# One-hot products read in pairs of elements, three batches normalised on GpSimd, and the half bias accumulated ahead of the gathers of groups 12 to 19

**Profile.** The page is one execution under the profiler, slowest core; times in us unless marked ns, Lnnn a source line. Parts: engine busy times, 40 slices in busy tenths (PEclk is TensorE's granted clock), DMA queues, the critical chain, the costliest instruction groups (busy, mean ns, idle before and its releaser), DMA issues.

```text
span 2306.3 us, 57423 instructions
## 1 busy us (share of the span) xinstructions
PE 2157.5 (94%) x22505; PEld 1863.6 (81%) x22505; DVE 1340.6 (58%) x3124; ACT 999.6 (43%) x2134; POOL 1111.1 (48%) x869
## 2 busy tenths in 40 slices
PE   5999988899999998999999999849999999999998
PEld 4389977789999997677777777639999999999997
DVE  7475544445555553578788877745555555555553
ACT  5433433334444432445555655524343444444442
POOL 3337556664445443222344543464777654444443
PEclk8599988999999999999999999969999999999999
DMA  9724555554444334112112121223444443434332
GB/s 358 269 49 100 108 109 102 102 112 98 89 96 92 95 65 90 50 39 76 40 59 73 62 76 41 95 89 91 99 92 102 89 103 85 101 87 99 88 80 33
DMA packets 145765, 218.10 MB, mean 95 GB/s; under 512 B 41216, under 2 KB 120848, under 8 KB 138384
## 3 DMA queue, kind: packets, MB, share of 16 engines
q0 software_dynamic: 56448, 77.08, 20.3%
q1 hardware_dynamic: 88432, 137.75, 17.7%
q10 hardware_dynamic: 704, 0.70, 0.1%
HBM read 145.14 MB, written 80.22 MB: 98 GB/s over the span
## 4 chain that ended last, share of the span: by engine, by line
PE 52%; DVE 4%; issue 2%; ACT 1%; POOL 0%; DMA 0%; POOLq 0%; DVEq 0%; ACTq 0%
PE bank L800 16%; PE bank L782 16%; PE bank L894 10%; PE bank L982 3%; PE bank L1015 2%; PE bank L950 1%; PE bank L769 1%; PE bank L1000 1%; PE bank L965 1%; PE bank L1054 1%; PE bank L912 1%; ACT xn_r L1243 0%; DVE aw L2116 0%; DVE lnr_mv L1624 0%; DVE yg L2202 0%
## 5 line engine op out<-in xcount | busy, mean ns | idle before, releaser
L1310 ACT ACTIVATE h<-bank 128x512 f32<-128x512 f32 x512 | 306.1, 598 | 860.1 <-PE bank L782 858.9
L2013 DVE CAST hh<-h 128x512 fp32r<-128x512 f32 x512 | 244.1, 477 | 693.0 <-ACT h L1310 692.5
L800 PE MATMUL bank<-w2h,hh 128*128 128x256 f32 x2048 | 582.2, 284 | 3.4 <-ACT yb L1329 3.1
L800 PE MATMUL bank<-w2l,hh 128*128 128x256 f32 x2048 | 575.9, 281 | 0.0
L800 PE MATMUL bank<-w2h,hl 128*128 128x256 f32 x2048 | 575.5, 281 | 0.0
L800 PEld LDWEIGHTS bank<-w2h,hh 128*128 128x128 f32 x2048 | 388.0, 189 | 46.5 <-ACT yb L1329 3.6
L800 PEld LDWEIGHTS bank<-w2h,hl 128*128 128x128 f32 x2048 | 387.0, 189 | 41.9
L800 PEld LDWEIGHTS bank<-w2l,hh 128*128 128x128 f32 x2048 | 387.9, 189 | 39.5
L782 PE MATMUL bank<-xh,w1h 128*128 128x512 f32 x1024 | 406.9, 397 | 1.7 <-DVE xl L2000 1.7
L782 PE MATMUL bank<-xh,w1l 128*128 128x512 f32 x1024 | 405.6, 396 | 0.0
L782 PE MATMUL bank<-xl,w1h 128*128 128x512 f32 x1024 | 405.3, 396 | 0.0
(11 more groups left out here) (263 smaller groups left out, 3102.0 us busy)
## 6 DMA issues: line engine op xcount, KB each, us to landing
stg<-in_L_ffn_w SPq DMA_DIRECT2D x64, 1024.0 KB, 5.7
xb<-acc SPq DMA_DIRECT2D x9, 1024.0 KB, 7.8
xa<-in_L_attn_x SPq DMA_DIRECT2D x8, 1024.0 KB, 14.7
acc<-xa SPq DMA_DIRECT2D x8, 1024.0 KB, 7.2
acc<-half_bias POOLq DMA_DIRECT2D x8, 1024.0 KB, 8.7
xn_rows<-xn_r SPq DMA_DIRECT2D x8, 1024.0 KB, 4.4
xr<-acc SPq DMA_DIRECT2D x7, 1024.0 KB, 5.4
out_rows<-xr SPq DMA_DIRECT2D x7, 1024.0 KB, 5.2
```

The costliest lines, as they stand in the source:

```text
L800: product = pe.matmul(tile_sum(j, t, end), a[:, fj, t * P:(t + 1) * P], c[:, fj, :], start=(fj == 0 and i == 0 and (end or t % 2 == 0)), s ...
L1310: act.activation(h32[fj % 2][:], bank[fj % 2][:], ACT.Gelu_apprx_tanh).then_inc(f.gelu, 1)
L2013: dve.tensor_copy(hh[:, fj, :], h32[fj % 2][:]).then_inc(f.hh, 1)
```

**Timings so far.**

| what | value |
|---|---|
| time, median of 3 runs (lowest to highest) | 2305.15 us (2299.73 to 2306.68) |
| the profiled execution's own time; its span | 2308.14 us; 2306.3 us |
| TensorE matmul busy | 2157.5 us, 94% of the span |
| VectorE, ScalarE, GpSimd busy | 58%, 43%, 48% |
| mean granted TensorE clock | 0.958 |
| chain that ended last | TensorE 52%, VectorE 4%, issue 2%, ScalarE 1% |
| GpSimd's adds to `acc` (L553), gathers (L517), scatters (L451) | 1.63, 1.10, 1.11 us each |
| accumulating bias transfers (`acc<-half_bias`) | 8 of 1024 KB, median 8.7 us to landing |

**Reference program.**

```python
x = x + 0.5 * ffn(layernorm(x), router_w, w1, w2, bias)
x = x + attention(layernorm(x), ...)
x = x + 0.5 * ffn(layernorm(x), router_w, w1, w2, bias)

def ffn(x, router_w, w1, w2, bias):
    scores = softmax(x @ router_w)
    weights, experts = top_k(scores, 2)
    out = 0
    for k in range(2):                     # first choice, second choice
        # rows sorted by expert, the first 1024 rows of each expert kept
        y = scatter_rows(gelu(gather_rows(x, experts[:, k]) @ w1) @ w2)
        out = out + y * weights[:, k]
    return out + bias
```

**Modification.** Four things are changed. The one-hot arrays are laid out with two tiles next to each other (`s=2`) instead of eight (`t`), and VectorE makes `vals` in four products a batch instead of one, each released to TensorE by itself. GpSimd normalises batches 0, 1 and 2, among its power steps, instead of 2 and 5 after them. The half bias is added in pairs 3 and 4 instead of 1 and 2, and is issued before the gather of the group three ahead instead of after it; those two pairs are unrolled on GpSimd. Some setup is moved: the first constants' load goes to the head of the SP queue, the product for the router's mean goes behind the first transposes, and three memsets and the halving of the bias change places on VectorE.

```diff
-                part_codes = part(P * NT // 2).rearrange("p (m t) -> p m t", t=NT)
-                column_codes = part(FC * NT // 2).rearrange("p (m t) -> p m t", t=NT)
-                spot = [part(P * NT // 2).rearrange("p (m t) -> p m t", t=NT) for i in range(2)]
-                column = [part(FC * NT // 2).rearrange("p (m t) -> p m t", t=NT) for i in range(2)]
-                vals = [part(VALUES * FC * NT // 2).rearrange("p (v m t) -> p v m t", v=VALUES, t=NT) for i in range(2)]
+                part_codes = part(P).rearrange("p (m s) -> p m s", s=2)
+                column_codes = part(FC).rearrange("p (m s) -> p m s", s=2)
+                spot = [part(P * NT // 2).rearrange("p (h m s) -> p h m s", m=P, s=2) for i in range(2)]
+                column = [part(FC * NT // 2).rearrange("p (h m s) -> p h m s", m=FC, s=2) for i in range(2)]
+                vals = [part(VALUES * FC * NT // 2).rearrange("p (h v m s) -> p h v m s", v=VALUES, m=FC, s=2) for i in range(2)]
...
+            sp.dma_start(cst[:, 0:EARLY_COLS], consts_in[:, 0:EARLY_COLS]).then_inc(S0.const, 16)
             for b in range(B):
                 sp.dma_start(xa[:, b], x_w[b, :, :, :]).then_inc(X0[b], 16)
...
             first_power(0)
+            first_norm(0)
             first_power(1)
+            first_norm(1)
             first_power(2)
             first_power(3)
-            for b in POOL_NORMS:
...
+            first_norm(2)
...
                 def add(p, j, end, g=None):
 
                     held(pool, tabs[j], p * 16 + 16)
-                    biased = r == 0 and isinstance(p, int) and p in (1, 2)
-                    if biased:
-                        add_bias((p - 1) * GE + j, p * (GE * GT * 16) + j * GT * 16)
+                    biased = r == 0 and isinstance(p, int) and p in (3, 4)
...
                         g3 = j + 3
                         g = p * GE + j if late else None
+                        if r == 0 and isinstance(p, int) and p in (3, 4):
+                            add_bias((p - 3) * GE + j, p * (GE * GT * 16) + j * GT * 16)
                         if not (last and g3 >= GE):
                             gather(g3 % GE, ...)
...
                 for p in range(3):
                     pair(p, False, True)
-                with pool.Fori(3, NP - 1) as p:
+                if r == 0:
+                    pair(3, False, False)
+                    pair(4, False, False)
+                with pool.Fori(5 if r == 0 else 3, NP - 1) as p:
                     pair(p, False, False)
...
                 pe.wait_ge(Q.spot, 2 * b + 2)
-                pe.wait_ge(Q.byd, b + 1)
                 for t in range(NT):
-                    last = pe.matmul(bank[5][:, 0:VALUES * FC], spot[b % 2][:, :, t], vals[b % 2][:, :, :, t].rearrange("p v m -> p (v m)"),
+                    if t % 2 == 0:
+                        pe.wait_ge(Q.byd, b * (NT // 2) + t // 2 + 1)
+                    last = pe.matmul(bank[5][:, 0:VALUES * FC], spot[b % 2][:, t // 2, :, t % 2], vals[b % 2][:, t // 2, :, :, t % 2].rearrange("p v m -> p (v m)"),
...
-                dve.tensor_tensor(vals[b % 2], column[b % 2].unsqueeze(1).to_broadcast([P, VALUES, FC, NT]),
-                                  entry[:, :, q].unsqueeze(2).to_broadcast([P, VALUES, FC, NT]), ALU.mult).then_inc(Q.byd, 1)
+                for h in range(NT // 2):
+                    two = slice(b * NT + 2 * h, b * NT + 2 * h + 2)
+                    dve.tensor_tensor(vals[b % 2][:, h], column[b % 2][:, h].unsqueeze(1).to_broadcast([P, VALUES, FC, 2]),
+                                      entry[:, :, two].unsqueeze(2).to_broadcast([P, VALUES, FC, 2]), ALU.mult).then_inc(Q.byd, 1)
...
-POOL_NORMS = (2, 5)
+POOL_NORMS = (0, 1, 2)
```

More of the change, by code:

```diff
@@ L165, in macaron_kernel @@
                 lg0 = [sb(f"lg0_{i}", [P, 2 * P], fp32, first) for i in range(2)]
-                sb("over_w1", [P, 2880], fp32, first)
-                work = sb('work', [P, 4864], fp32, first)
+                sb("over_w1", [P, 2880 + P * 3 + FC * 3], fp32, first)
+                work = sb('work', [P, 4864 - P * 3 - FC * 3], fp32, first)
                 taken = [0]
@@ L465, in _, with first_norm @@
             pool.wait_ge(S0.const2, 16)
[L466 to L471, removed]
-            for b in POOL_NORMS:
+            def first_norm(b):
                 pool.wait_ge(Q.lnnm, b // 2 + 1)
-                pool.wait_ge((Q.xns0, Q.xns1)[b % 2], b // 2 * 16)
+                if b >= 2:
+                    pool.wait_ge((Q.xns0, Q.xns1)[b % 2], b // 2 * 16)
                 for t in range(NT):
@@ L477, in _ @@
                     pool.tensor_scalar((xr, xb)[b % 2][:, t, :], xa[:, b, t, :], ln0.rs[:, q:q + 1], ln0.nm[:, q:q + 1], ALU.mult, ALU.add).then_inc(Q.xnp, 1)
+            pool.tensor_copy(column_codes, K_["colcode"].unsqueeze(2).to_broadcast([P, FC, 2])).then_inc(Q.codes, 1)
+            pool.tensor_copy(part_codes, K_["partcode"].unsqueeze(2).to_broadcast([P, P, 2])).then_inc(Q.codes, 1)
+            first_power(0)
+            first_norm(0)
+            first_power(1)
+            first_norm(1)
+            first_power(2)
+            first_power(3)
+            first_norm(2)
             def ffn(r):
@@ L548, in add @@
                     if biased:
-                        held(pool, Q.biased, ((p - 1) * GE + j + 1) * 16)
+                        held(pool, Q.biased, ((p - 3) * GE + j + 1) * 16)
                     for t in range(GT):
@@ L682, in _ @@
             pe.wait_ge(S0.const, 16)
-            pe.wait_ge(S0.rw, 16)
             pe.wait_ge(S0.memset, 2)
@@ L719, in _, with router_mean @@
             whole = uscn[:, :, :, NT - 1]
+            def router_mean():
+                pe.wait_ge(S0.rw, 16)
+                for k in range(KC):
+                    last = pe.matmul(bank[3][:, 2 * P:2 * P + E], ones[:], rw[:, k, :], start=(k == 0), stop=(k == KC - 1))
+                last.then_inc(Q.cnt, 1)
             def rank_products(k, o):
@@ L733, in table @@
                 pe.wait_ge(Q.spot, 2 * b + 2)
-                pe.wait_ge(Q.byd, b + 1)
                 for t in range(NT):
-                    last = pe.matmul(bank[5][:, 0:VALUES * FC], spot[b % 2][:, :, t], vals[b % 2][:, :, :, t].rearrange("p v m -> p (v m)"),
+                    if t % 2 == 0:
+                        pe.wait_ge(Q.byd, b * (NT // 2) + t // 2 + 1)
+                    last = pe.matmul(bank[5][:, 0:VALUES * FC], spot[b % 2][:, t // 2, :, t % 2], vals[b % 2][:, t // 2, :, :, t % 2].rearrange("p v m -> p (v m)"),
                                      start=(b == 0 and t == 0), stop=(b == B - 1 and t == NT - 1), skip_group_check=True)
                 last.then_inc(Q.table, 1)
-            for k in range(KC):
-                last = pe.matmul(bank[3][:, 2 * P:2 * P + E], ones[:], rw[:, k, :], start=(k == 0), stop=(k == KC - 1))
-            last.then_inc(Q.cnt, 1)
             for b in range(B):
@@ L745, in _ @@
                 first_turn(b, 1)
+                if b == 0:
+                    router_mean()
                 if b >= 1:
@@ L1280, in _ @@
             act.dma_start(rw[:], router_w.rearrange("(k p) e -> p k e", p=P)).then_inc(S0.rw, 16)
-            act.dma_start(cst[:, 0:EARLY_COLS], consts_in[:, 0:EARLY_COLS]).then_inc(S0.const, 16)
             act.dma_start(cst[:, EARLY_COLS:ncol], consts_in[:, EARLY_COLS:ncol]).then_inc(S0.const2, 16)
@@ L1292, in _ @@
                     first_norm(b, j)
-                if b == 0:
+                if b == ACT_NORMS[0]:
                     first_exponents()
@@ L1793, in centre @@
             def centre():
[L1795 to L1798, removed]
                 dve.wait_ge(Q.rwc, 1)
@@ L1914, in one_hots @@
                 if b >= 2:
-                    dve.wait_ge(Q.byd, b - 1)
+                    dve.wait_ge(Q.byd, (b - 1) * (NT // 2))
                     dve.wait_ge(Q.table, b - 1)
-                dve.tensor_tensor(column[b % 2], column_codes, code[:, 1:2, q].to_broadcast([P, FC, NT]), ALU.is_equal).then_inc(Q.spot, 1)
-                dve.tensor_tensor(spot[b % 2], part_codes, code[:, 0:1, q].to_broadcast([P, P, NT]), ALU.is_equal).then_inc(Q.spot, 1)
+                pairs = lambda a: a.rearrange("p (h s) -> p h s", s=2).unsqueeze(2)
+                dve.tensor_tensor(column[b % 2], column_codes.unsqueeze(1).to_broadcast([P, NT // 2, FC, 2]),
+                                  pairs(code[:, 1, q]).to_broadcast([P, NT // 2, FC, 2]), ALU.is_equal).then_inc(Q.spot, 1)
+                dve.tensor_tensor(spot[b % 2], part_codes.unsqueeze(1).to_broadcast([P, NT // 2, P, 2]),
+                                  pairs(code[:, 0, q]).to_broadcast([P, NT // 2, P, 2]), ALU.is_equal).then_inc(Q.spot, 1)
                 dve.wait_ge(Q.spot, 2 * b + 1)
-                dve.tensor_tensor(vals[b % 2], column[b % 2].unsqueeze(1).to_broadcast([P, VALUES, FC, NT]),
-                                  entry[:, :, q].unsqueeze(2).to_broadcast([P, VALUES, FC, NT]), ALU.mult).then_inc(Q.byd, 1)
```

(12 more changed lines are left out.)

**Estimate beforehand.** TensorE was taken to bound the kernel nearly everywhere, except in the first feed-forward's groups 4 to 11 and ahead of its first gather. 2305 − 48 (groups) − 16 (front) = 2241 us, range 2226 to 2264.

**Outcome.** New time over old: 0.9782, so faster.

The changed kernel took 2253.44 us (median of 4 runs, 2252.40 to 2253.65), the kernel before beside it 2303.77 us (median of 4, 2299.73 to 2306.68): a ratio of 0.9782, 95% interval 0.9765 to 0.9799, some 50 us less. The profiled execution's span fell from 2306.3 to 2251.7 us, 54.6 us.

A forecast was written before the change was run, and what follows sets the result against it.

The forecast's parts named there:

- Step 1: First feed-forward's groups 4 to 11: biases in groups without scatters, ahead of the gather, take back 48 us.
- Step 2: GpSimd's cycle in the groups with the bias: 24.5 us, against TensorE's 23 us a group.
- the lead that I counted on: The gathers' lead in the first feed-forward covers a lack of some 1.5 us in eight groups.
- Step 3: Front's table: about 0.28 us a product instead of 0.57; VectorE's 2.7 us a batch sets the pace, some 22 us.
- Step 4: End of the front: first gather at about 80 us instead of 96.5, a gain of 16 us.
- Step 5: Front's stores: with three batches normalised on GpSimd, the last store of normalised rows should land near 78 us.

**Why the prediction was right in the groups and expected too much of the front.**

**The main cause.** The kernel gained 50 us because GpSimd's cycle in the first feed-forward fell from some 31 us to TensorE's 23 us a group. Before, eight groups had gathers, six scatters, adds and a bias transfer of 1 MB, behind which GpSimd stood 8.8 us, in series; TensorE waited 32.2 us for gathers there and ran at a granted clock of 0.91. After, the same 240 us hold 1566 matmuls instead of 1250. With the bias part alone on the kernel before, the time was 2256.8 us, 93% of the gain (46.8 of 50.3 us).

**Step 1: the groups give back 48 us.** Right: the stage fell by 47.7 us. I gave two reasons together, groups without scatters and a bias issued ahead of the gathers. The runs show that the first is enough and the second nearly: with the groups changed and the bias behind the gather the stage took 772.6 us against the changed kernel's 772.7; with the order changed and the scatters beside it, 779.0. Before, GpSimd's cycle was some 8 us above TensorE's pace. The scatters, 8.2 us of issue a group, were as long as that, and without them the cycle was 22.8 us with the landing still in it. The order alone left it at 25.5 us in the mean, with 4.8 us of waits for gathers. Doing both gains nothing over the groups alone here.

**Step 2: the cycle of 24.5 us, a little above TensorE's.** The terms were 7.7 for the adds, 7 for the last add's landing, 1.0 and 8.8 for the bias. The landing was mis-sized: from the last add's issue to the bias there are 4.4 us with the issue itself in it (476.81 to 481.22), a wait of 2.85. I had taken the 8.6 us of a tile's median, but no row of the kernel before shows how long an add takes to land: that median is of the eight bias transfers and one store of zeros. Where these terms alone held GpSimd, the cycle was 20.1 us (bias to bias, 414.48 to 434.60); later ones are 22.5 to 24.1 us, at TensorE's pace. So GpSimd has some 3 us to spare in each of these groups, and the lead that I counted on is not used. That the stage came out as forecast in spite of the wrong term is in part luck: where the cycle was 25.5 us, 6.3 us were lost in the stage, lead and all.

**Step 3: products of 0.28 us, with VectorE at 2.7 us a batch setting the pace.** Right: 0.286 us at the low clock level and 0.196 at the high one, 2.55 us a batch on VectorE, and 21.0 us for the table's stage where I had 22. VectorE nearly kept its speed with runs of two elements: 1.68 us for four products of 640 elements, where one of 2560 had taken 1.48.

**Step 4: the first gather at about 80 us instead of 96.5.** This failed: 90.62 us, 5.9 us gained instead of 16. I had looked at the power steps on GpSimd as what could hold up VectorE, and not at ScalarE: its exponents for the routing follow its first normalising pass, which the change made batch 3, and batch 3 needs the buffer of batch 1, whose store, issued at 43.47 us, landed at 56.2 us. VectorE stood 16.68 us for them. One line of the change shows it, beside the new list:

```diff
-                if b == 0:
+                if b == ACT_NORMS[0]:
                     first_exponents()
```

**Step 5: the normalised rows landed near 78 us.** Too early as well: in the changed kernel the last store was issued at 77.33 us and landed at 81.33, which did not show in the time, since the table came later still. With the exponents moved ahead the table was there at 76.6 us, but the stores had moved too: the last one landed at 87.15 us, the first gather followed at 88.33 us, and the time stayed at 2253.99 us. So even without the failed step the front would not have gained the 16 us: the table and the stores are two gates at nearly the same place. The stores' gate moved because GpSimd's pass ran into VectorE's one-hots, 10.05 us instead of 4.32. With that pass given to ScalarE as well, the gather started at 83.60 us and the time was 2247.07 us, not all of it from the front. In both kernels, whose first gather waited for the stores, the gathers took 12 us to TensorE's first transpose instead of 7.9, and the DMA engines were full meanwhile (share 1.01 to 1.02, against 0.37 in the changed kernel): the transfers of the setup that follow the stores (zero rows, slot tables, attention weights) are issued in the same microseconds. That these slowed the gathers is what the traces suggest; no run moved them.

**The sum.** 2305 − 48 − 16 = 2241 us was 12 us too low. About 10 us of that is step 4. Some 3 us more are the execution from which the stages before were read: it took 2308.14 us, while the sum starts from 2305. The attention and the second feed-forward, which no edit touches, took 1372.3 to 1379.4 us in the eight profiled kernels, so a few microseconds either way are scatter.

**What to carry to other kernels.**

Where one engine issues gathers, stores and accumulations in series, add up its cycle per group and compare it with the bounding engine's: what counts is getting below that pace, and of two remedies the simpler may do it all. A wait that ends at two gates, here the table and the stored rows, gains only as far as the second gate allows, so put both times down before counting on the first. When a change alters a list of who does what, look for everything that hangs on the first or last item of that list.

**What the runs showed of the hardware.**

- A GpSimd instruction over one 128x256 f32 tile took 0.56 us with VectorE idle, 1.42 to 1.56 us beside VectorE's bf16 products of two SBUF operands, and one that met these back to back took 6.54 us, until the last of them was over. VectorE's own products slowed beside the first kind, from 1.68 to 1.89 us for four, and hardly beside the last (1.69 to 1.70). Why GpSimd took turns in the one case and waited to the end in the other is not shown.
- Pauses of about 5 us on TensorE left a granted clock of 0.91 over the stretch: 32.2 us of idle time cost 50 us.
- A transfer of 1 MB that accumulates in DRAM took 8.7 us to land; GpSimd's adds of 128 rows in the changed kernel, measured from issue, 3.9 us at the median.
